# Differential attention with a gated feed-forward layer: denominators multiplied instead of inverted, and another order of the last group and the tail

**Profile.** The page is one execution under the profiler, slowest core; times in us unless marked ns, Lnnn a source line. Parts: engine busy times, 40 slices in busy tenths (PEclk is TensorE's granted clock), DMA queues, the critical chain, the costliest instruction groups (busy, mean ns, idle before and its releaser), DMA issues.

```text
span 439.4 us, 16522 instructions
## 1 busy us (share of the span) xinstructions
PE 395.6 (90%) x5720; PEld 186.5 (42%) x5721; DVE 397.3 (90%) x565; ACT 350.9 (80%) x732; POOL 225.2 (51%) x514
## 2 busy tenths in 40 slices
PE   5846999999999999999999999999999999999882
PEld 3512444444444444444444444444444444445552
DVE  1889999999999999999999999999999999773854
ACT  2520799999999999999999999999999999787143
POOL 7300132565656565656565656565656565558412
PEclk9975599999999999999999999999999999999998
DMA  5564254321121111111111111111111110000011
GB/s 141 177 215 145 90 194 148 98 51 51 51 53 48 48 48 48 48 48 48 48 48 49 48 48 49 48 48 48 48 48 48 48 50 28 26 3 1 1 49 48
DMA packets 21390, 28.44 MB, mean 65 GB/s; under 512 B 4960, under 2 KB 9952, under 8 KB 21232
## 3 DMA queue, kind: packets, MB, share of 16 engines
q1 hardware_dynamic: 20768, 27.58, 20.9%
q10 hardware_dynamic: 592, 0.46, 0.3%
HBM read 20.39 MB, written 9.47 MB: 68 GB/s over the span
## 4 chain that ended last, share of the span: by engine, by line
PE 60%; DVE 13%; ACT 12%; issue 9%; DMA 2%; SPq 1%; POOL 1%; ACTq 1%; DVEq 0%; POOLq 0%
PE acc L677 26%; PE mx L595 13%; DVE part_max L1133 10%; ACT e_buf L1028 10%; PE ex L647 8%; PE ex L685 3%; PE mx L604 2%; PE ex L631 1%; SPq L316 1%; DMA x_tok<-in_L_attn_x 1%; PE mx L814 1%; PE mx L769 1%; PE mx L677 1%; PE ex L696 1%; POOL rs L545 1%
## 5 line engine op out<-in xcount | busy, mean ns | idle before, releaser
L1133 DVE TENSOR_REDUCE part_max<-mx 128x2 f32<-128x1024 f32 (+2 forms) x288 | 334.8, 1211 | 6.3 <-PE mx L595 2.3
L1028 ACT ACTIVATE e_buf<-ex 128x512 f32<-128x512 f32 x576 | 306.2, 601 | 36.5 <-PE ex L647 30.7
L516 POOL TENSOR_SCALAR_AFFINE_SELECT e_buf<-e_buf 128x256 f32<-128x256 f32 x256 | 100.7, 411 | 168.9 <-ACT e_buf L1028 168.7
L677 PE MATMUL acc<-e_buf,v_grp 128*32 128x256 f32 x2756 | 181.5, 352 | 4.1 <-issue 2.5
L647 PE MATMUL ex<-qe,ke 26*128 26x512 bf16 (+3 forms) x768 | 144.7, 333 | 0.7 <-ACT e_buf L1028 0.6
L595 PE MATMUL mx<-km,qm 29*128 29x128 bf16 (+3 forms) x1280 | 116.9, 270 | 12.8 <-DVE part_max L1133 10.0
L595 PEld LDWEIGHTS mx<-km,qm 26*128 26x128 bf16 (+1 forms) x1280 | 41.7, 93 | 113.8 <-DVE part_max L1133 73.5
L677 PEld LDWEIGHTS acc<-e_buf,v_grp 128*32 128x32 f32 x2756 | 64.8, 109 | 55.8 <-issue 35.5
L647 PEld LDWEIGHTS ex<-qe,ke 26*128 26x128 bf16 x768 | 45.4, 91 | 20.7 <-ACT e_buf L1028 8.2
L499 POOL TENSOR_TENSOR r_rms<-sq_eps,minus_half 128x16 f32<-128x16 f32 x15 | 43.7, 2912 | 0.1
L604 PE MATMUL mx<-mask,pick 32*128 32x128 bf16 x512 | 25.8, 220 | 0.0
(11 more groups left out here) (137 smaller groups left out, 253.6 us busy)
## 6 DMA issues: line engine op xcount, KB each, us to landing
qm<-q_rows SPq DMA_DIRECT2D x32, 128.0 KB, 2.5
km<-k_rows SPq DMA_DIRECT2D x32, 128.0 KB, 2.7
qe<-q_rows SPq DMA_DIRECT2D x32, 128.0 KB, 2.5
ke<-k_rows SPq DMA_DIRECT2D x32, 128.0 KB, 2.7
q_rows<-part_q SPq DMA_DIRECT2D x6, 256.0 KB, 3.0
k_rows<-part_k SPq DMA_DIRECT2D x6, 256.0 KB, 3.3
q_rows<-part_q SPq DMA_DIRECT2D x6, 192.0 KB
k_rows<-part_k SPq DMA_DIRECT2D x6, 192.0 KB
```

Of the source, the lines that this page charges most:

```text
L516: pool.affine_select(out=e, in_=e, compare_op=ALU.is_ge, fill=0.0, base=0, pattern=[[0, PAIR], [1, P]], channel_multiplier=-1)\
L677: last = pe.matmul(out, v, e, start=first, stop=over, skip_group_check=True)
L1028: nc.scalar.activation(e_buf[:, b, i, :], ex[:, ex_slot(b, i) % EX_BANKS, :], ACT.Exp).then_inc(s["exped"], 1)
L1133: nc.vector.tensor_reduce(target, mx_of(n, pr, m)[:].rearrange("p s (a b) -> p s a b", a=a), AX.X, ALU.max).then_inc(s["maxed"], 1)
```

**Starting point.**

| | before |
|---|---|
| time of the profiled execution | 441.16 us, span 439.4 us |
| median of the timed runs | 441.94 us |
| TensorE (PE) busy | 395.6 us, 90% |
| VectorE (DVE) busy | 397.3 us, 90% |
| ScalarE (ACT) busy | 350.9 us, 80% |
| GpSimd (POOL) busy | 225.2 us, 51% |
| from 100 to 200 us: PE, DVE, ACT, POOL busy | 96.20, 98.93, 91.77, 57.79 us |
| from 395 to 408.5 us (end of the last sums): PE, DVE, ACT, POOL busy | 13.34, 6.15, 8.91, 9.82 us |
| from 408.5 to 421.5 us: PE, DVE, ACT, POOL busy | 9.36, 11.27, 4.05, 6.80 us |
| chain that ended last | PE 60%, DVE 13%, ACT 12%, issue 9% |
| eight tiles scaled on VectorE by `apply_norm` in the tail | 2.14 us |

**Computes.**

```python
q = (x @ Wq).reshape(B, S, 2 * H, d).transpose(0, 2, 1, 3) * scaling
k, v = ...                                     # in the same way; v has width 2 * d
probs = softmax(where(causal_mask, -inf, q @ k^T)).reshape(B, H, 2, S, S)
attn = (probs[:, :, 0] - lam * probs[:, :, 1]) @ v
attn = attn * rsqrt(mean(attn * attn, axis=-1) + RMS_EPS) * rms_w * (1.0 - LAMBDA_INIT)
x = layernorm(x + attn.transpose(0, 2, 1, 3).reshape(B, S, 2 * H * d) @ Wo)

xr = mu_r * x + (1.0 - mu_r) * x_prev          # x_prev: x one position back
xk = mu_k * x + (1.0 - mu_k) * x_prev
out = sigmoid(xr @ W_r) * (square(relu(xk @ W_k)) @ W_v)
x = layernorm(x + out)
```

**Patch.** VectorE's reciprocal of a group's denominators goes. GpSimd multiplies each sub-head's sums with the other's denominator, and scales the epsilon of the root by the square of the product of both; the common factor drops out in the root. In the last group this normalisation stands in burst 0 of the last pair and no longer in burst 2. Chunk 1's three feed-forward products stand in the tail, between those of chunk 2, and `keep_busy` is gone. The first half of the last sums is turned in burst 7, no longer behind burst 8. The roots, and the order of VectorE and ScalarE in the tail, change with it; x1 of chunks 2 and 3 is scaled on VectorE.

```diff
-TAKE_AT, TURN_AT, MAXIMA_AT, INVERT_AT = 3, 7, 5, 2
+TAKE_AT, TURN_AT, MAXIMA_AT = 3, 7, 5
+NORM_AT_LAST = 0
+HALF_AT = LAG + FIRST_HALF
+NORM_STEPS = 13
-        side = [main[0], main[1], ex[:, 0, :], ex[:, 1, :]]
+        side = [wide[2], ex[:, 2, :], ex[:, 0, :], ex[:, 1, :]]
...
             def normalise(n, par):
...
-                pool.wait_ge(s["den_inverted"], n + 1).then_inc(s["norm_seen"], 1)
-                pool.tensor_tensor(r_lam[:], r_den[par][:], lam_pair[:], ALU.mult).then_inc(s["norm_steps"], 1)
+                pool.wait_ge(s["o_stored"], 2 * n + 2).then_inc(s["norm_seen"], 1)
+                pool.tensor_tensor(by_lam, den[0], lam, ALU.mult).then_inc(s["norm_steps"], 1)
+                pool.tensor_tensor(scaled[:, 0], tok[:, 0, :, :, 0:VW], wide_den[1], ALU.mult)\
+                    .then_inc(s["norm_steps"], 1)
+                pool.tensor_tensor(both, den[0], den[1], ALU.mult).then_inc(s["norm_steps"], 1)
                 seen(1)
-                pool.tensor_tensor(o_scaled[:], o_tok[par][:, :, 0:VW],
-                                   r_lam[:].unsqueeze(2).broadcast_to([P, NB * SUBS, VW]),
-                                   ALU.mult).then_inc(s["norm_steps"], 1)
+                pool.tensor_tensor(scaled[:, 1], tok[:, 1, :, :, 0:VW], wide_den[0], ALU.mult)\
+                    .then_inc(s["norm_steps"], 1)
+                seen(3)
+                pool.tensor_tensor(den_eps[:], den_both[:], eps_tile[:], ALU.mult).then_inc(s["norm_steps"], 1)
+                seen(5)
+                pool.tensor_tensor(eps_den[:], den_eps[:], den_both[:], ALU.mult).then_inc(s["norm_steps"], 1)
...
-                pool.tensor_tensor(sq_eps[:], sq1[:], eps_tile[:], ALU.add).then_inc(s["norm_steps"], 1)
+                pool.tensor_tensor(sq_eps[:], sq1[:], eps_den[:], ALU.add).then_inc(s["norm_steps"], 1)
...
-                    if (pr, k) == (1, 2) and not (isinstance(g, int) and g == 0):
+                    if (pr, k) == (1, NORM_AT_LAST if isinstance(g, int) and g == NG - 1 else 2) \
+                            and not (isinstance(g, int) and g == 0):
                         normalise(g - 1, 1 - par)
-                    if (pr, k) == (1, 2) and isinstance(g, int) and g == NG - 1:
-                        place_attn(g - 1)
+                        if isinstance(g, int) and g == NG - 1:
+                            place_attn(g - 1)
...
-            beside = {(0, 2): [(root1, 0)], (0, 7): [(root1, 1)], (1, 7): [(root2, 0)], (1, 8): [(root_half, 0)]}
+            beside = {(0, 2): [(root1, 0)], (0, 3): [(root1, 1)], (1, 3): [(root2, 0)], (1, 8): [(root_half, 0)]}
...
-            for stage, arg in ((root_half, 1), (root2, 1), (root1, 2), (root1, 3), (root2, 2), (root2, 3)):
+            for stage, arg in ((root_half, 1), (root1, 2), (root1, 3), (root2, 1), (root2, 2), (root2, 3)):
...
-                      (0, 4): [(project, 1)], (0, 8): [(turn_x1, 0)], (1, 0): [(turn_x1, 1)], (1, 1): [(ffn_k, 0)],
-                      (1, 2): [(ffn_r, 0)], (1, 3): [(ffn_k, 1)], (1, 4): [(ffn_o, 0)], (1, 5): [(ffn_r, 1)],
-                      (1, 7): [(ffn_o, 1)]}
+                      (0, 4): [(project, 1)], (0, 7): [(turn_x1, 0)], (0, 8): [(turn_x1, 1)],
+                      (1, 1): [(ffn_k, 0)], (1, 2): [(ffn_r, 0)], (1, 4): [(ffn_o, 0)]}
...
+                    if b == HALF_AT and static and n == NPAIR - 1:
+                        turn_sums(NPAIR, pr, acc[:, 0:HALF])
                     if b >= LAG:
                         sum_burst(g, par, pr, b - LAG)
...
-                    if b == NQ - 1 and static and n == NPAIR - 1:
-                        turn_sums(NPAIR, pr, acc[:, 0:HALF])
...
             turn_sums(NPAIR + 1, 0, last_acc)
-            keep_busy(14)
             turn_attn(2)
+            ffn_k(1)
             project(2)
+            ffn_r(1)
             turn_attn(3)
             project(3)
-            keep_busy(10)
             turn_x1(2)
+            ffn_o(1)
             ffn_k(2)
             ffn_r(2)
...
             copy_attn(2)
+            relu_k(1)
+            gate_r(1)
             copy_attn(3)
-            apply1(2)
+            apply2(0)
             copy_x1(2)
-            apply1(3)
...
+            apply2(1)
             apply2(2)
-            apply2(3, 2)
+            apply2(3, 1)
...
-                if (pr, b) == (1, INVERT_AT) and not (static and g == 0):
-                    invert(g - 1, 1 - par)
...
-            square_k(1)
-            normalise_half(0)
+            normalise_half(0)
+            place_half(0)
+            normalise_half(1)
+            norm_attn(2, lambda: place_half(1))
+            square_k(1)
+            apply1(2)
+            norm_attn(3)
             gate_ffn(1)
-            normalise_half(1)
-            place_half(0)
+            apply1(3)
+            square_k(2)
             norm_ffn(1)
-            place_half(1)
-            norm_attn(2)
-            norm_attn(3)
-            apply2(0)
-            apply2(1)
-            for ch in (2, 3):
-                square_k(ch)
-                gate_ffn(ch)
-                norm_ffn(ch)
-            apply2(3, 2)
+            gate_ffn(2)
+            norm_ffn(2, lambda: square_k(3))
+            gate_ffn(3)
+            norm_ffn(3)
+            apply2(3, 1)
```

**After the run.** New time over old: 0.9952, so close to no change.

The changed kernel took 439.65 us (median of 20 runs, 438.58 to 441.05) against 441.94 us (20 runs) for the kernel before: a ratio of 0.9952, 95% interval 0.9942 to 0.9962. It is 2.3 us faster, less than half of the 5.0 us forecast. The profiled execution of the changed kernel is the longest of its 20 runs (441.05 us), so differences of about a microsecond between single traces are also differences between executions.

The account below looks back on a forecast made before the run. VectorE and TensorE were taken as nearly full in the loop, TensorE as most of the last pair's chain. Gains of 1.0 + 1.6 + 1.3 + 0.8 + 0.3 = 5.0 us gave 436.9 us, range 434.3 to 439.7 us.

Parts of the forecast that it names:

- The late masks would take back 0.8 us: Last pair: normalisation and its 2.91 us root precede the masks of quads 1 and 2, late for bursts 5 and 6; costs 0.8 us.
- the full stall: Late masks stall TensorE for the whole root and scaling, the tail queues on VectorE: 442.5 us; slower was given 0.03.
- Removing the reciprocal gives back 1.0 us of its 5.1 us: Repeating groups: 15 x 0.34 = 5.1 us leave VectorE, largely covered by slack in the ring; perhaps 1.0 us gained.
- slack: Ring of TensorE, ScalarE and VectorE in the repeating groups: said to largely pay for the reciprocal, 0.34 us every second pair.
- Taking chunk 1's products out of the last pair gives 2.4 us: Last pair, mostly TensorE-bound: three products leave, ScalarE's exponentials then set the pace; some 0.8 us each, 2.4 us gained.
- The tail gives 1.3 + 0.8 + 0.3 = 2.4 us: After the last sums: idle products gone 1.3 us, chunk 2's x1 scaled on VectorE 0.8 us, last output split 0.3 us.

**Why the prediction was wrong.**

The forecast was 5.0 us faster (436.9 us); the kernel became 2.3 us faster (439.65 against 441.94 us). The direction was right, the size was not.

**The main cause: a root put ahead of causal masks on GpSimd.** In the last pair the changed kernel runs GpSimd's normalisation of the group before, with its 2.91 us root and 0.85 us of placing, before the masks of quads 1 and 2. The masks of quad 1 end at 400.8 us, while TensorE wants them from 396.9 us on. TensorE stands for 4.0 us, ScalarE for 4.5 us, and after the wait TensorE's granted clock is 0.50 until about 409 us. With only the root and the placing moved behind those masks the kernel took 434.84 us (ratio to the kernel before 0.9843, 0.9827 to 0.9860, against 0.9952), with the whole normalisation moved 435.33 us. So this one place in the order costs 4.8 us by the medians.

Step by step:

- *The late masks would take back 0.8 us.* This step failed: they take 4.8 us. I saw that they would be late but did not lay the masks' end against the burst that needs them. The rows of the kernel before allowed it: the normalisation began at 396.55 us there and the placing ended at 402.98 + 0.85 = 403.8 us, so 7.3 us in all:

```profile
396.55 0.25 POOL L475 TENSOR_TENSOR r_lam<-r_den,lam_pair 128x32 f32<-128x32 f32 x1
...
402.98 0.85 POOL L504 TENSOR_TENSOR attn_n<-attn,r_rms 128x32 f32<-128x32 f32 x4 [0.18 <-POOL r_rms L499]
```

  In the changed kernel it began at 390.8 us and ended at 400.1 us, 9.2 us with the added products and the slower ones, while the scores of burst 5 started at 396.55 us. I named the full stall as the way to the other side, and gave it too little.
- *The stall was priced by its length alone.* It costs more. The wait is 4.0 us. From the sums of burst 5 to the last sums the changed kernel then needs 411.32 - 400.94 = 10.4 us, and 405.24 - 397.13 = 8.1 us with the root moved, a further 2.3 us. With TensorE kept busy by unread products during the same wait, the stretch took 9.0 us and the kernel 438.24 us. So of the 2.3 us at least 1.4 us are the lower clock. Wait and slower stretch make 6.3 us; what reaches the end is 4.8 us by the medians.
- *Removing the reciprocal gives back 1.0 us of its 5.1 us.* Mis-sized: with nothing else changed it made the kernel 2.3 us faster (439.88 us, ratio 0.9947, 0.9933 to 0.9961). The traces show 1.3 us of it, in the loop (317.25 us before, 315.98 us without the reciprocal); where the other 1.0 us of the timed runs lies is open. I compared the pair with the reciprocal (10.99 us) with the one without (10.98 us) and took the equal lengths for slack. They say little: the two pairs form one ring, and what one pair loses, its neighbour can still carry. From 127 to 346 us groups of 21.8 and 22.0 us alternated before, each with its reciprocal; without it each took 21.82 us. Nor did VectorE's idle time take the rest up: its idle time before the maxima from 100 to 370 us was 2.9 us before and 2.6 us after. Its own instructions grew longer, the 18 maxima of a group from 1210 to 1219 ns in the mean, 0.16 us a group; the traces do not show why.
- *Taking chunk 1's products out of the last pair gives 2.4 us.* Nearly right once the masks are in time, 0.5 us too high. From the scores of the last group's burst 2 to the last sums the kernel before needs 408.44 - 381.85 = 26.6 us, the kernel with the root moved 405.24 - 380.57 = 24.7 us: 1.9 us.
- *Left out: the beginning of the last group.* Before, TensorE waited 0.9 us for VectorE's last maximum before it turned the first chunk's attention. The changed kernel waits for one maximum fewer (`NU * NPAIR - 1` in `turn_attn`), stands for none there, and from the last `row_max` to the scores of burst 2 needs 3.3 instead of 4.1 us. With the products on GpSimd alone, where this wait is as before, it is 4.1 us. The wait in the kernel before:

```profile
377.83 0.63 PE L761 MATMUL mx<-identf,attn_n 128*128 128x128 f32 x4 [0.88 <-DVE part_max L1133]
```

- *The tail gives 1.3 + 0.8 + 0.3 = 2.4 us.* Low. From the last sums to the end the changed kernel needs 27.1 us instead of 31.0 us, 3.9 us less; 3.4 us of it are gained before x1 of chunk 2, the output of the first layer norm, is turned (8.3 us after the last sums instead of 11.7 us; with the root moved 8.9 us). Part of this is a shift: because the sums end late, attention's first half is normalised beside them. With the root moved the tail needs 432.9 - 405.2 = 27.7 us, 3.3 us less than before.
- The sum with the terms of the traces: 1.3 + 0.8 + 1.9 + 3.3 = 7.3 us without the late masks, where 6.9 us were measured with the root moved (ratio 0.9843). The forecast had 1.0 + 2.4 + 2.4 = 5.8 us there. The late masks take 4.8 us back, which leaves 2.1 us; 2.3 us were measured. So the other terms were too low by 1.1 us together, and the late masks alone, too low by 4.0 us, put the time off.

That the first half of the last sums is turned in burst 7 plays no part in the loss: with it turned behind burst 8 again, and the masks as late, the kernel took 439.78 us.

**What to carry to other kernels.**

Before work is put earlier on an engine that is only half busy, lay its end against the next thing that engine owes to a busy one: here 3.8 us of root and placing on GpSimd (54% busy) stood in front of 1.5 us of masks and cost 4.8 us. Price a stall of TensorE with what the clock takes after it, not with its length alone. And in a ring of alternating stages, read the gain of a removed instruction from the whole loop, not from one stage or one period: one group of this kernel said 0.15 us, the one ahead of it nothing, and the loop 1.3 us.

**What the runs showed of the hardware.**

- In the wait of 4 us in which TensorE was all but idle, its granted clock went from 1.00 to 0.50 (2.4 to 1.2 GHz): the twelve sum products took 1.08 us instead of 0.64 us. With the wait filled by unread products the clock still fell, to 0.50 in the window from 405 us, after two windows of 2 us in which TensorE was busy for 1.52 and 1.59 us; in the kernel with the root moved it stayed at 1.00 through the same bursts, with windows of 1.46, 1.76 and 1.86 us. So the fill postponed the fall, and what set it off is left open. The Trainium skill, "TensorE: Matmul & The Clock Gate", section "What's actually happening", says that the throttled state is the default and that activity releases it, between two levels only; the windows of 0.50 and 1.00 agree.
- GpSimd's products took longer beside VectorE's work on SBUF. The three products that open the normalisation took 0.66, 0.90 and 0.69 us in the kernel with only the root moved, while VectorE mixed x and squared k, and 0.23, 0.42 and 0.24 us in the kernel with the whole normalisation later, where VectorE was idle. The timelines (start us, us, engine, line, operation) of the kernel with the root moved and of the one with all of it moved:

```profile
391.05 0.66 POOL L488 TENSOR_TENSOR r_lam<-o_tok,lam_pair 128x16 f32<-128x16 f32 x1
391.66 0.90 POOL L489 TENSOR_TENSOR o_scaled<-o_tok 128x128 f32<-128x128 f32 x1
```

```profile
394.28 0.23 POOL L488 TENSOR_TENSOR r_lam<-o_tok,lam_pair 128x16 f32<-128x16 f32 x1
394.46 0.42 POOL L489 TENSOR_TENSOR o_scaled<-o_tok 128x128 f32<-128x128 f32 x1
```

  In the changed kernel the three took 0.65, 0.90 and 0.69 us, so 2.24 - 0.89 = 1.35 us of the masks' lateness are this. The Trainium skill, "GPSIMD Engine Reference", section "Specifications", says that GpSimd's SBUF interfaces are shared with VectorE and contended by its instructions with two SBUF inputs; the rows agree, as VectorE's mixing reads two tiles of SBUF and its squaring takes one tile as both inputs. That it is these instructions and no others was not tried.
